# Merging two diagonal key blocks of an attention step, and running the statistics of a projection chunk one chunk earlier

**Profile.** The page is one execution under the profiler, slowest core; times in us unless marked ns, Lnnn a source line. Parts: engine busy times, 40 slices in busy tenths (PEclk is TensorE's granted clock), DMA queues, the critical chain, the costliest instruction groups (busy, mean ns, idle before and its releaser), DMA issues. The chain is left out here.

```text
span 1965.7 us, 43129 instructions
## 1 busy us (share of the span) xinstructions
PE 1746.4 (89%) x17855; PEld 676.0 (34%) x17855; DVE 1503.5 (76%) x1761; ACT 1406.9 (72%) x2915; POOL 339.6 (17%) x379
## 2 busy tenths in 40 slices
PE   5888888999999899999999999999999998887773
PEld 3444442333333333333333333333233332225442
DVE  3546558999979798988989798989789894106776
ACT  2222226888978888888888898888788888874443
POOL 7212210101010111111110101011111111013443
PEclk9989998999999999999999999999899998887876
DMA  3333220111110101010111111010101010403661
GB/s 100 123 107 105 84 68 22 29 31 41 29 38 21 43 16 43 23 36 30 29 30 38 34 30 42 16 43 16 43 28 30 30 29 19 141 18 105 187 203 63
DMA packets 102492, 106.36 MB, mean 54 GB/s; under 512 B 19092, under 2 KB 85912, under 8 KB 102296
## 3 DMA queue, kind: packets, MB, share of 16 engines
q1 hardware_dynamic: 102296, 103.60, 17.6%
HBM read 60.56 MB, written 42.47 MB: 52 GB/s over the span
## 5 line engine op out<-in xcount | busy, mean ns | idle before, releaser
L915 ACT ACTIVATE prob<-psum 128x512 f32<-128x512 f32 (+3 forms) x2560 | 1224.2, 532 | 214.0 <-PE psum L822 171.6
L346 DVE TENSOR_REDUCE pmax<-psum 128x2 f32<-128x1024 f32 (+1 forms) x960 | 1107.0, 1215 | 165.1 <-PE psum L259 128.0
L842 PE MATMUL psum<-prob,V 128*32 128x256 f32 (+1 forms) x10240 | 752.6, 367 | 9.9 <-ACT ust L904 7.2
L822 PE MATMUL psum<-Q,K 50*128 50x512 f16 (+3 forms) x2560 | 465.6, 359 | 50.9 <-ACT prob L915 40.9
L931 POOL TENSOR_SCALAR_AFFINE_SELECT prob<-prob 128x512 f32<-128x512 f32 x256 | 162.9, 636 | 1322.0 <-ACT prob L915 1322.0
L842 PEld LDWEIGHTS psum<-prob,V 128*32 128x32 f32 x10240 | 204.5, 109 | 331.2 <-issue 259.2
L259 PE MATMUL psum<-K,Q 48*128 48x512 f16 x1536 | 301.7, 395 | 13.2 <-DMA K<-k_parts 8.4
L822 PEld LDWEIGHTS psum<-Q,K 50*128 50x128 f16 x2560 | 125.7, 93 | 304.9 <-ACT prob L915 275.7
L259 PEld LDWEIGHTS psum<-K,Q 48*128 48x128 f16 x1536 | 72.3, 93 | 283.6 <-issue 159.7
L346 DVE TENSOR_REDUCE pblk<-psum 128x8 f32<-128x1024 f32 x128 | 152.2, 1217 | 8.9 <-PE psum L278 8.4
L278 PE MATMUL psum<-K,Q 48*128 48x512 f16 (+3 forms) x1024 | 126.8, 300 | 0.0
(11 more groups left out here) (104 smaller groups left out, 741.0 us busy)
## 6 DMA issues: line engine op xcount, KB each, us to landing
f_x<-in_L_attn_x SPq DMA_DIRECT2D x32, 512.0 KB, 3.9
unnormalised<-ust SPq DMA_DIRECT2D x64, 256.0 KB, 3.1
q_parts<-part SPq DMA_DIRECT2D x64, 128.0 KB
k_parts<-part SPq DMA_DIRECT2D x64, 128.0 KB
Q<-q_parts SPq DMA_DIRECT2D x128, 64.0 KB, 2.4
K<-k_parts SPq DMA_DIRECT2D x128, 64.0 KB, 2.0
f_us<-unnormalised SPq DMA_DIRECT2D x32, 256.0 KB
f_rs<-inverse_sums SPq DMA_DIRECT2D x32, 256.0 KB
```

Of the source, the lines that this page charges most:

```text
L346: nc.vector.tensor_reduce(to, of, axis=AX.X, op=ALU.max).then_inc(mx_free, 1)
L822: nc.tensor.matmul(PS[:, SB + (i + half) % RING, 0:CH - lo], K[it % 2][rows, pair, kb * P:(kb + 1) * P], Q[it % 2][rows, pair, c * CH + lo ...
L842: m = nc.tensor.matmul(PS[32 * h:32 * h + 32, UB, cols], V[:, it // NG * NT + kb, col:col + 32], prob[(it * NSTEP + k) % PRING][:, h, cols ...
L915: nc.scalar.activation(prob[g % PRING][:, h, 0:n], PS[:, SB + i % RING, 0:n], ACT.Exp, scale=by).then_inc(exp_done, 1)
```

**Timings so far.**

| what | us |
|---|---|
| median of 3 runs (lowest to highest) | 1966.17 (1963.51 to 1981.74) |
| the profiled execution, its time and its span | 1967.51, 1965.7 |
| first exponential of the attention, last exponential (start) | 305.1, 1761.9 |
| TensorE, VectorE, ScalarE busy between 50 and 300 | 212.1, 140.1, 66.6 |
| TensorE, VectorE, ScalarE busy between 500 and 1000 | 475.7, 443.3, 428.6 |
| TensorE, VectorE, ScalarE busy between 1750 and 1966 | 140.0, 139.7, 90.7 |
| one of the 64 normalisations on GpSimd (128x256), four to a chunk | 1.22 |
| normalisation of chunk 0 on GpSimd, start and length | 12.80, 4.83 |
| last value projection of chunk 15 ends; transpose of the maxima; first scores start | 296.5; 297.8; 304.5 |

**Reference program.**

```python
def _L0_attn_ref(x, Wq, Wk, Wv, Wo, bo):
    q = split_heads(x @ Wq)
    k = split_heads(x @ Wk)
    v = split_heads(x @ Wv)
    scores = jnp.einsum('bhqd,bhkd->bhqk', q, k) * HEAD ** (-0.5)
    causal = jnp.tril(jnp.ones((S, S), dtype=bool))
    scores = jnp.where(causal, scores, -jnp.inf)
    weights = jax.nn.softmax(scores, axis=-1)
    out = jnp.einsum('bhqk,bhkd->bhqd', weights, v)
    out = out.transpose(0, 2, 1, 3).reshape(B, S, N_EMBD)
    return out @ Wo + bo
...
x = x + _L0_attn_ref(_layernorm(x, axis=-1), Wq, Wk, Wv, Wo, bo)
x = x + _L0_ffn_ref(_layernorm(x, axis=-1), rhs)
```

**Modification.** Attention: in each chunk, the second diagonal block (384 queries) and the fourth (128 queries) share one tile of 512 columns for each head: two score products write its two parts, one exponential covers it, and two mask operations follow. Its values are multiplied in one block of 384 and one of 128 columns. The third diagonal block (256 queries) comes after it, and its values are one block of 256 columns. An iteration has 36 steps instead of 40. The constants of the model in `place_turns` are changed with it.

Projection: the statistics, variance, root and reciprocal of chunk n+2 are all made in chunk n, so that GpSimd can normalise it then. The first two chunks are normalised on VectorE. The turns of the first iteration go into chunks 2 to 14; the maxima are combined, transposed and sent to Q in chunk 15. The wait for the stores of the last chunks moves into the attention stage.

```diff
-STEPS = [(c, kb) for c in reversed(range(NCH)) for kb in range(TPC * (c + 1))]
+def steps_of_iteration():
+    steps = []
+    for c in reversed(range(NCH)):
+        first = TPC * c
+        steps += [(c, [(kb, 0, CH)]) for kb in range(first + 1)]
+        steps += [(c, [(first + 1, 0, CH - P), (first + 3, CH - P, P)]), (c, [(first + 2, 0, CH // 2)])]
+    return steps
...
+def value_blocks(k):
+    _, parts = STEPS[k]
+    if parts[0][2] == CH:
+        return [(parts[0][0], at, at, CH // 2) for at in (0, CH // 2)]
+    return [(kb, at, CH - n, n) for kb, at, n in parts]
...
-    hop, land, mask, rows, block = 0.12, 0.27, 0.85, 6.0, 0.14
+    hop, land, mask, rows, block, change = 0.12, 0.27, 0.85, 6.0, 0.145, 0.093
...
+def max_rows(sp, Q, M, it):
+    sp.wait_ge(M.mT_ready, it + 1)
+    for i in range(MPARTS):
+        for half in range(2):
+            row = half * HALF + HROWS + i
+            at = i * G * NT + half * 2 * NT
+            sp.dma_start(Q[it % 2][row:row + 1, :, :].rearrange("p h (q n) -> p (h q) n", n=P),
+                         M.mT[at:at + 2 * NT, :]).then_inc(M.mrows_in, 16)
...
-        places = (NC - FIRST) * PLACES
+        places = (NC - 1 - FIRST) * PLACES
...
+                    if n == NC - 1 and i == 0:
+                        max_rows(sp, A.Q, M, 0)
...
             def normalise(n):
                 s = n % 2
                 pool.wait_ge(rstd_ready, n + 1)
-                if n >= 2:
-                    pool.wait_ge(tposed, n - 1)
+                pool.wait_ge(xn_ready, n)
+                pool.wait_ge(tposed, n - 1)
...
-            normalise(0)
-            normalise(1)
-            pool.wait_ge(xn_ready, 2)
...
+            def normalise(n):
+                s = n % 2
+                dve.wait_ge(rstd_ready, n + 1)
+                for t in range(TPC):
+                    i = nc.vector.tensor_scalar(xn[s][:, t, :], xs[s][:, t, :], mv[s][:, t, 0:1],
+                                                rstd[s][:, t:t + 1], ALU.subtract, ALU.mult)
+                i.then_inc(xn_ready, 1)
...
+                if n == NC - 1 and place == 0:
+                    combine_maxima(nc, dve, 0, M)
+                if n == NC - 1 and place == 2:
+                    take_maxima(nc, dve, 0, PS, M)
...
                 low_part(n, 1)
                 turns(n, 1)
-                if n >= 1 and n + 1 < NC:
-                    one_over_std(n + 1)
                 low_part(n, 2)
                 turns(n, 2)
                 low_part(n, 3)
+                if n + 2 < NC:
+                    statistics(n + 2)
                 turns(n, 3)
                 if n + 2 < NC:
-                    statistics(n + 2)
+                    variance(n + 2)
                 turns(n, 4)
                 if n + 2 < NC:
-                    variance(n + 2)
+                    one_over_std(n + 2)
                 turns(n, 5)
-            max_turn_on_dve(nc, dve, TAIL[0], PS, M)
...
                 for j in range(KC):
+                    if j == 1 and n + 2 < NC:
+                        root(n + 2)
...
-                for half in range(2):
-                    rows = slice(half * HALF, half * HALF + SROWS)
-                    nc.tensor.matmul(PS[:, SB + (i + half) % RING, 0:CH - lo],
-                                     K[it % 2][rows, pair, kb * P:(kb + 1) * P],
-                                     Q[it % 2][rows, pair, c * CH + lo:(c + 1) * CH], start=True, stop=True
-                                     ).then_inc(s_ready, 1)
...
+                for j, (kb, at, n) in enumerate(parts):
+                    for half in range(2):
+                        rows = slice(half * HALF, half * HALF + SROWS)
+                        m = nc.tensor.matmul(PS[:, SB + (i + half) % RING, at:at + n],
+                                             K[it % 2][rows, pair, kb * P:(kb + 1) * P],
+                                             Q[it % 2][rows, pair, (c + 1) * CH - n:(c + 1) * CH], start=j == 0,
+                                             stop=j == len(parts) - 1, skip_group_check=True)
...
                 for h in range(G):
                     col = VS * ((it % NG) * G + h)
-                    m = nc.tensor.matmul(PS[32 * h:32 * h + 32, UB, cols], V[:, it // NG * NT + kb, col:col + 32],
-                                         prob[(it * NSTEP + k) % PRING][:, h, cols.start - lo:cols.stop - lo],
-                                         start=kb == 0 and not second, stop=kb == TPC * (c + 1) - 1,
-                                         skip_group_check=True)
-                if second:
+                    m = nc.tensor.matmul(PS[32 * h:32 * h + 32, UB, to:to + n], V[:, it // NG * NT + kb, col:col + 32],
+                                         prob[(it * NSTEP + k) % PRING][:, h, at:at + n],
+                                         start=kb == 0 and block == 0, stop=k in ENDS, skip_group_check=True)
+                if block == len(VALUES[k]) - 1:
                     m.then_inc(p_free, 1)
```

More of the change, by code:

```diff
@@ L38 @@
 EXPONENT = 0x7F800000
-STEPS = [(c, kb) for c in reversed(range(NCH)) for kb in range(TPC * (c + 1))]
+def steps_of_iteration():
[5 more added lines that the diff above has]
+    return steps
+STEPS = steps_of_iteration()
 NSTEP = len(STEPS)
+WIDE = [sum(n for _, _, n in parts) for _, parts in STEPS]
+ON_DIAGONAL = [0, 1, 3, 2]
 LAG = 3
 PRING = 4
-def step_cols(c, kb):
-    return max(0, kb - TPC * c) * P
+def value_blocks(k):
[3 more added lines that the diff above has]
+    return [(kb, at, CH - n, n) for kb, at, n in parts]
 def kinds_of_iteration():
@@ L87 @@
 RING = 3
-ENDS = [k for k, (c, kb) in enumerate(STEPS) if kb == TPC * (c + 1) - 1]
+ENDS = [k for k in range(NSTEP) if k + 1 == NSTEP or STEPS[k + 1][0] != STEPS[k][0]]
+VALUES = [value_blocks(k) for k in range(NSTEP)]
 def place_turns():
-    hop, land, mask, rows, block = 0.12, 0.27, 0.85, 6.0, 0.14
-    wide = [CH - step_cols(c, kb) for c, kb in STEPS]
+    hop, land, mask, rows, block, change = 0.12, 0.27, 0.85, 6.0, 0.145, 0.093
     n = TAIL[0] + 1
-    tail_at, staged, exp_at, val_at, turn_at, act, vec, pe = {0: 0.0}, {}, {}, {}, [0.0] * n, 0.0, 0.0, 0.0
+    tail_at, staged, exp_at, val_at, turn_at = {0: 0.0}, {}, {}, {}, [0.0] * n
+    act = vec = pe = 0.0
+    after_values = True
     upto = {}
@@ L131, in place_turns @@
             if slot % 2 == 1:
-                if g < LAG:
+                v = g - LAG
+                if v < 0 or slot // 2 >= len(VALUES[v % NSTEP]):
                     continue
-                v = g - LAG
-                (c, kb), w = STEPS[v % NSTEP], wide[v % NSTEP]
-                ready = exp_at[v, G - 1] + hop + (mask if kb >= TPC * c else 0.0)
+                c, parts = STEPS[v % NSTEP]
+                kb, _, _, wide = VALUES[v % NSTEP][slot // 2]
+                ready = exp_at[v, G - 1] + hop
+                if kb >= TPC * c:
+                    ready += mask * (slot // 2 + 1 if len(parts) > 1 else 1)
                 if kb == 0 and v:
@@ L141, in place_turns @@
                 upto[g, slot] = n
-                pe = max(pe, ready) + w * 2 / 2400 + block
+                pe = max(pe, ready) + wide * 4 / 2400 + block + (0.0 if after_values else change)
                 val_at[v] = pe
+                after_values = True
                 continue
@@ L205, in attention_buffers @@
     A.chunk_in = [[ctx.enter_context(nc.semaphore(f"chunk_in{p}{c}")) for c in range(NCH)] for p in range(2)]
+    A.stored = [ctx.enter_context(nc.semaphore(f"stored{s}")) for s in range(2)]
+    A.STORES = 16 * 2 * 2 * KC
     A.LOADS = 8
@@ new lines, in combine_maxima @@
+def combine_maxima(nc, dve, it, M):
+    pmax, pblk, negm, mparts, comb, COMB = M.pmax, M.pblk, M.negm, M.mparts, M.comb, M.COMB
+    dve.wait_ge(M.mx_free, TAIL[it])
+    blk = pblk[:].rearrange("p f h a j -> p (f h a) j")
+    top = pmax[:].rearrange("p f h (a t) j -> p (f h a) t j", t=TPC)
+    nc.vector.tensor_reduce(top[:, :, 2, 3], blk[:, :, 0:3], axis=AX.X, op=ALU.max)
+    nc.vector.tensor_copy(top[:, :, 0, 3], blk[:, :, 3]).then_inc(comb, 1)
+    dve.wait_ge(comb, it * COMB + 1)
+    nc.vector.tensor_reduce(negm[:], pmax[:].rearrange("p f h q j -> p (f h q) j"), axis=AX.X, op=ALU.max,
+                            negate=True).then_inc(comb, 1)
+    dve.wait_ge(comb, it * COMB + 2)
+    nc.vector.tensor_scalar(mparts[:, 0, :], negm[:], 1.0 / ONE, None, ALU.mult).then_inc(comb, 1)
+    dve.wait_ge(comb, it * COMB + 3)
+    nc.vector.scalar_tensor_tensor(out=mparts[:, 1, :], in0=negm[:], scalar=1.0 / ONE, in1=mparts[:, 0, :],
+                                   op0=ALU.mult, op1=ALU.subtract).then_inc(M.mp_ready, 1)
@@ L322, in max_turn_on_dve, with take_maxima @@
+def take_maxima(nc, dve, it, PS, M):
+    n = TAIL[it]
+    if it >= 1:
+        dve.wait_ge(M.mrows_in, it * M.MROWS)
+    dve.wait_ge(M.mx_ready, n + 1)
+    nc.vector.tensor_copy(M.mT[:], PS[:, M.MB + 2 * (n % 2), :].bitcast(F16)[:, 0:P]).then_inc(M.mx_free, 1)
```

(63 more changed lines are left out.)

60 lines of the change are left out of this document (17 added, 43 removed).

**Forecast.** TensorE was taken to bound projection (with waits for GpSimd's rows) and attention, VectorE close behind there. Terms 32 + 4 + 2 + 32 = 70 us, less 5 for replacement waits: 1966 - 65 = 1901 us, range 1880 to 1930.

**After the run.** Change in run time: -5.5%.

The changed kernel takes 1861.74 us (median of 4 runs, 1853.69 to 1867.42) where the kernel before takes 1965.06: a ratio of 0.9453, 95% interval 0.939 to 0.9516. That is 103 us less. The forecast was 1901 us with a range of 1880 to 1930, so 64 us less: the direction was right, the size was not.

A forecast was written before the change was run, and what follows sets the result against it.

The forecast's parts named there:

- Attention, the price of a merged step: Attention: TensorE sets pace; three value blocks and about as many kind changes fewer per chunk save 2 us an iteration, 32 in 16.
- Attention, the placement: Placement model: still puts several turns ahead of the first scores; no attention term, new stalls only in the 1975 us case.
- Attention, the limit by VectorE: Attention: VectorE's reductions stay at 89 us in 100, so part of the gain is lost to its pace.
- Projection, the wait: Projection: 38.4 us of TensorE waits for GpSimd's normalised rows in 14 waits; 32 us counted as gained.
- Projection, the clock: Projection: denser TensorE work lowers the granted clock further; part of the 1975 us case (slower by over 1%: 0.02).
- Start, chunk 0: Projection start: normalising chunk 0 on VectorE takes about 1 us instead of 4.83, not behind a memset; 4 us gained.
- Between the stages: Between projection and attention: row maxima sent earlier bring only about 2 us; VectorE's pace keeps most of the gap.

**Why the prediction was right in direction and too small.**

Main cause. The profiled executions differ by 114 us: 46.5 in the projection, 63.7 in the attention and 3.7 behind it. The attention's share is the merged step (one step in each chunk less), less what new placement constants cost. These belong to a small build-time model that fixes ahead of which products the turns are issued; a turn is two banks of scores and one reduction, for the row maxima of the next iteration. With the merge and the old placement constants the attention took 1340.9 us instead of 1456.8, 115.9 us less; the new constants gave 52.2 us of that back. The projection's share is one operation: with the reciprocal alone put a chunk later again, the first exponential came at 304.6 instead of 258.6 us.

**Attention, the price of a merged step: the step that failed.** The prediction said that TensorE sets the pace, that its columns stay, and that a merge therefore saves the fixed costs of three value blocks and three changes of kind in a chunk, 0.4 to 0.7 us, so 2 us in an iteration of 91. Measured were 115.9 / 16 = 7.2 us an iteration, or 1.8 us for each merged step (one in a chunk, four tiles wide). An iteration without waits for K and without half clock took 89.4 us in the kernel before and 83.8 with merged steps and old constants. Of these 5.6 us, 3.3 are TensorE's busy time (85.11 to 81.77), where the prediction had 1.7 to 2.8, and 2.3 are idle time of TensorE (4.3 to 2.0), which it held constant: it saw that ScalarE idles for TensorE ahead of the 128-column tiles and that these go, but gave that no term. The remaining 1.6 us an iteration, 26 in all, lie in iterations of the kernel before that were longer than 89.4 us; the two longest, 94.9 and 94.4, each have a wait for K and 10 us at half clock. Nothing of this was in the sum either.

The price itself was laid to the wrong thing. The prediction took 0.14 us for each value block. With 12 of the blocks of an iteration split in two, the halves one right behind the other, TensorE's busy time between 500 and 1000 us was 487.7 us against 487.8, and an iteration took 83.8 us as before. So the 0.14 us comes with the change between kinds of products, and the merge saves it because TensorE goes back and forth between values and scores less often.

How the idle time goes can be read in one chunk; no run isolates it. The exponentials around a step of 128 columns in the kernel before (timeline, ScalarE alone):

```profile
704.70 1.41 ACT L915 ACTIVATE prob<-psum 128x256 f32<-128x256 f32 x4 [0.20 <-PE psum L822]
706.47 0.45 ACT L915 ACTIVATE prob<-psum 128x128 f32<-128x128 f32 x2 [0.36 <-PE psum L822]
707.36 0.45 ACT L915 ACTIVATE prob<-psum 128x128 f32<-128x128 f32 x2 [0.44 <-PE psum L822]
708.53 0.60 ACT L915 ACTIVATE prob<-psum 128x512 f32<-128x512 f32 x1 [0.73 <-PE psum L822]
```

The step of 128 columns lasts 708.53 - 706.47 = 2.06 us, for 0.9 us of ScalarE's work. The time is TensorE's: values run three steps behind scores, so between these narrow scores it multiplies the two full value blocks of an older step, and does the turns. The narrow value blocks come three steps later, beside full scores:

```profile
712.80 0.32 PE L842 MATMUL psum<-prob,V 128*32 128x64 f32 x8
...
713.94 0.32 PE L842 MATMUL psum<-prob,V 128*32 128x64 f32 x8
```

From 712.80 to 713.94 is 1.14 us, as much as between two full blocks a little later (717.69 to 718.84), although a block of 64 columns is half as long; there VectorE's reductions (14.90 us for a run of 13, 1.15 each) and two full exponentials (6.59 us for 12, so 1.10) are as long as that. So in this chunk TensorE binds where ScalarE's tiles are narrow, and VectorE and ScalarE where TensorE's are. The prediction's average, TensorE at 95% busy, hid this. Merging 384 and 128 makes both sides full at once and takes that step of 2 us away, for 0.1 us more on each of the four tiles. By this the merge would bring an estimated 2.06 - 4 x 0.11 = 1.6 us in each chunk; measured were 1.4 in the undisturbed iterations and 1.8 over all.

**Attention, the placement: not in the sum at all.** The prediction mentioned the placement model only for the first turns. In the changed kernel TensorE reaches a turn of the next iteration before its K chunk has landed, 11 times between 350 and 1550 us, 10.1 us in all, and since it works in order, scores and values stand behind it: VectorE waits 75.7 us in that window. The stalls are 0.5 to 1.2 us each, and behind five of them, by at most 4 us, the granted clock falls to half (1.2 GHz) for 3 to 10 us; two of them and the stretches that follow (timeline; busy time by stretch, the clock being the number after POOL's):

```profile
1221.21 0.61 PE L302 MATMUL psum<-K,Q 48*128 48x512 f16 x4 [1.05 <-DMA K<-k_parts]
...
1313.27 0.61 PE L302 MATMUL psum<-K,Q 48*128 48x512 f16 x4 [1.00 <-DMA K<-k_parts]
```
```profile
1223.00:1233.00 10.00, 9.90 (x62) 1.69 (x62) 7.03 (x6) 5.95 (x12) 0.00 (x0) 0.50 0.24 69
...
1315.00:1325.00 10.00, 9.82 (x62) 1.74 (x62) 7.09 (x6) 6.01 (x12) 0.00 (x0) 0.50 0.22 71
```

With those turns placed 3 us later and the new constants kept, the waits for K were gone and the attention took 1358.8 us instead of 1393.1. Of these 34 us, 25 are in the five iterations in which the clock had fallen behind such a wait (88.9 to 92.1 us there, 84.3 to 85.7 with the later place). So about 25 of the 52 us are these stalls with their clock. What the others are was not isolated: an iteration without a stall takes about 85.7 us with the new constants, 84.3 to 85.7 with the later place and 83.8 with the old constants, and VectorE waits 28.0 us for TensorE's scores between 350 and 1550 us with the old constants, 49.9 with the later place. The kernel before has such waits too (7.5 us in 10 times); with merged steps and old constants there were none.

That two errors of opposite sign, 84 us too little for the merge (116 against 32) and 52 us too little for the placement, left a miss of 32 us in this stage is chance.

**Attention, the limit by VectorE: right, but not reached.** The prediction held that VectorE would take part of the gain. With the merge and the old constants it is busy 476.5 of 500 us and TensorE 487.8, which leaves little to gain without less work. In the changed kernel VectorE stays short of that, at 461.9 and 448.2 in the two stretches of 500 us.

**Projection, the wait: right, counted small.** GpSimd was to normalise a chunk earlier, so that TensorE's wait for its rows goes. All 38.4 us of that wait went, where 32 were counted. From the first query projection to the end of the last value projection the stage fell from 22.49-296.47 to 25.93-247.82 us, by 52.1 us.

**Projection, the clock: the sign was wrong.** The prediction saw the lower clock of the projection as a risk of denser work. It was the result of the waits: before, the granted clock was 0.93, 0.86, 0.97 and 0.90 in the four stretches from 50 to 250 us while TensorE was busy 41.5 to 44 of 50 us; after, it was 1.00 in all four at 47.6 to 49.5. With the wait put back it was 0.97, 1.00, 0.97 and 0.86. The second of the four, before and after:

```profile
100.00:150.00 50.00, 44.03 (x159) 24.09 (x158) 25.44 (x45) 12.72 (x22) 9.65 (x8) 0.86 0.33 99
```
```profile
100.00:150.00 50.00, 49.50 (x208) 25.73 (x206) 37.35 (x69) 16.35 (x28) 14.47 (x12) 1.00 0.43 134
```

The two levels are 1.2 and 2.4 GHz. Beyond the wait the stage gained 52.1 - 38.4 = 13.7 us, and nearly all of that is the clock: the products that follow each wait got shorter, the transposes from 22.2 to 16.2 us in all and the value projection from 69.2 to 62.2 (420 to 388 ns in the mean), 13.0 us together, while those of queries and keys stayed at 63 and 62 us. The Trainium skill describes this in "TensorE: Matmul & The Clock Gate", section "HAM oscillation — how this bites in real kernels": an array that repeatedly stands for its data between bursts falls to half rate and pays for it in each round. The trace agrees in part: TensorE stood 2.1 to 3.3 us in each of 14 chunks, but the clock fell in seven stretches, 34 us in all, and not behind each pause.

**Start, chunk 0: the sign was wrong.** The prediction counted 4 us gained, with 1 us for the normalisation on VectorE. It took 9.47 us and the first query projection came 3.4 us later than before (25.93 against 22.49). VectorE's four instructions ended at 21.07 us, just behind GpSimd's fills of K, which ended at 19.89. One by one they took 1.24, 3.67, 3.68 and 1.11 us, and each but the last ended just behind the start of GpSimd's next fill. With the fills begun after the first two normalisations the four took 1.38 us and the first query projection started at 17.87; in that one run the first exponential came only 1.6 us earlier, as the fills then held up chunk 2. This is what the Trainium skill says in "SBUF — State Buffer", section "Who interferes with whom": a `tensor_scalar` of VectorE in a two-port mode and a GpSimd instruction share a pair of ports that one of them holds for its whole length. That the fills are behind it is measured; that it is the port lock is the page's explanation, which no run here separates.

**Between the stages: wrong, small.** Two us were to be gained by sending the row maxima earlier. From the end of the last value projection to the first exponential it took 305.13 - 296.47 = 8.7 us before and 258.58 - 247.82 = 10.8 us after. In the changed kernel TensorE stood 2.84 us ahead of the first turn, the clock was at half from 250 us on (before: from 301.6), and ScalarE's table load, which before had ended 4.7 us ahead of the first exponential, now ends right before it:

```profile
250.66 0.35 PE L316 MATMUL psum<-mask,maskid 64*128 64x128 bf16 x4 [2.84 <-PEq L463]
...
257.28 1.28 ACT L971 ACT_TABLE_LOAD   x1 [8.84 <-PE psum L875]
```

**What to carry to other kernels.**

Price a merge or a removed step by how long that step lasts in the timeline, not by the fixed costs it takes from the busiest engine: in a pipeline with a lag, the engine that binds changes from step to step, and an average of 95% busy does not say so. Where one engine takes work in order and another kind of work is slotted in ahead of time, look for waits on transfers after each re-placement; here they and the lower clock behind them cost about 25 us, and 3 us more of margin in a build-time model took them away. A fixed cost read from a timeline may belong to the change between two kinds of work and not to each piece: split a piece in place to find out. Short waits of TensorE in every round cost their length and a lower clock after it, so put operations that feed it a round ahead first.

**What the hardware showed that was not expected.**

- Four `tensor_scalar` instructions of VectorE (128x256, f32) took 9.47 us beside GpSimd's fills and 1.38 us without them; the VectorE reductions from PSUM kept about 1.21 us throughout.
- A pause of TensorE of 1.24 us for a K chunk, in a stretch of 7 us in which it was busy 4.77, was followed by 7 us at a granted clock of 0.52; two pauses of 1.05 and 1.00 us were followed by 10 us each at 0.50.
- One value block of 384 columns held TensorE 0.78 us up to the start of the next kind of product, two of 192 issued back to back 0.79.
- With no such pause the clock stayed at 1.00 through 1000 us at 487 of 500 us busy: dense work did not lower it on this one core.
